# Eight cores: two 16-head attentions whose steps are ordered by a written plan

**Trace summary.** The page is one execution under the profiler, slowest core; times in us unless marked ns, Lnnn a source line. Parts: engine busy times, 40 slices in busy tenths (PEclk is TensorE's granted clock), DMA queues, the critical chain, the costliest instruction groups (busy, mean ns, idle before and its releaser), DMA issues. The chain is left out here.

```text
span 471.5 us, 7382 instructions; the slowest of 8 cores (465.5 to 471.5 us)
## 1 busy us (share of the span) xinstructions
PE 410.0 (87%) x2489; PEld 250.5 (53%) x2489; DVE 296.7 (63%) x743; ACT 233.8 (50%) x451; POOL 117.3 (25%) x178
## 2 busy tenths in 40 slices
PE   5879899999999997778499997788899898997992
PEld 2436555455446544443465563776474454544892
DVE  7389997979447600548888700445859869574533
ACT  1504276767876563440267772447375333322653
POOL 5041504321124222009500000504001365510000
PEclk9877899999999998786599997698979999999898
DMA  5260010000000000013005100790614100000000
GB/s 119 52 148 1 1 36 9 3 6 6 6 8 6 11 2 1 0 37 90 0 1 159 29 6 1 215 284 13 161 28 120 40 0 1 0 1 1 2 1 11
DMA packets 24953, 19.09 MB, mean 40 GB/s; under 512 B 11124, under 2 KB 22484, under 8 KB 24660
## 3 DMA queue, kind: packets, MB, share of 16 engines
q1 hardware_dynamic: 24484, 18.23, 15.5%
q0 software_dynamic: 432, 0.39, 0.3%
HBM read 10.96 MB, written 1.18 MB: 26 GB/s over the span
## 5 line engine op out<-in xcount | busy, mean ns | idle before, releaser
L559 ACT ACTIVATE attn_pr<-psum 128x512 f32<-128x512 f32 (+1 forms) x216 | 112.6, 585 | 55.0 <-PE psum L693 54.0
L681 PE MATMUL psum<-kpad,qp 128*128 128x512 f32 (+3 forms) x256 | 94.4, 436 | 6.5 <-ACT qp L545 2.2
L618 DVE TENSOR_REDUCE attn_mx<-psum 128x1 f32<-128x512 f32 x128 | 82.1, 684 | 14.0 <-PE psum L681 13.6
L693 PE MATMUL psum<-qp,kpad 128*128 128x256 f32 (+3 forms) x320 | 80.1, 341 | 1.4 <-ACT attn_pr L559 1.0
L614 DVE CUSTOM_DVE_ANT_0 psum<-psum,maskq_sb 128x128 f32<-128x128 f32 (+3 forms) x128 | 59.1, 521 | 25.1 <-PE psum L681 24.5
L681 PEld LDWEIGHTS psum<-kpad,qp 128*128 128x128 f32 x256 | 47.7, 206 | 50.4 <-issue 27.6
L693 PEld LDWEIGHTS psum<-qp,kpad 128*128 128x128 f32 x320 | 53.8, 196 | 22.5 <-ACT attn_pr L559 13.0
L706 PE MATMUL psum<-attn_pr,v 128*32 128x256 f32 (+3 forms) x640 | 61.3, 455 | 0.4 <-POOL attn_pr L522 0.2
L515 POOL TENSOR_SCALAR kpad<-kc,rows_sb,onerow_sb 128x512 fp32r<-128x512 f32 x48 | 36.2, 773 | 23.3 <-DMA kc<-khi 23.3
L522 POOL TENSOR_SCALAR_AFFINE_SELECT attn_pr<-attn_pr 128x512 f32<-128x512 f32 x32 | 20.4, 637 | 79.0 <-ACT attn_pr L559 79.0
L130 PE MATMUL psum<-maskq_sb 128*128 128x512 bf16 (+1 forms) x124 | 33.8, 427 | 4.3 <-PEq L67 3.1
(11 more groups left out here) (189 smaller groups left out, 619.2 us busy)
## 6 DMA issues: line engine op xcount, KB each, us to landing
ex_w<-in_w SPq DMA_DIRECT2D x44, 128.0 KB, 3.6
kc<-khi SPq DMA_DIRECT2D x12, 128.0 KB, 2.3
attn_qa<-attn_qa SPq DMA_DIRECT2D x2, 512.0 KB, 4.1
attn_kb<-attn_ka SPq DMA_DIRECT2D x2, 512.0 KB, 4.6
attn_values<-attn_vs SPq DMA_DIRECT2D x2, 512.0 KB, 3.8
ex_w<-attn_values SPq DMA_DIRECT2D x2, 512.0 KB
kc<-klo SPq DMA_DIRECT2D x6, 128.0 KB, 2.3
qp<-qhi SPq DMA_DIRECT2D x6, 128.0 KB, 2.4
```

The costliest lines, as they stand in the source:

```text
L559: act.activation(pr[chunk_no[n, c] % RING][:, j:j + heads, a:a + w], tiles[at % TILES][:, 0:heads * w].rearrange("p (j q) -> p j q", q=w), ...
L618: last_read = dve.reduce_max(dst, w[:, 0:heads * keys].rearrange("p (j k) -> p j k", j=heads), AX.X, negate=True)
L681: last = pe.matmul(w[:, keys * h:keys * h + keys], qp[:, job.g, q:q + P], kpad[:, job.g, j + h, BANK * x:BANK * x + keys], start=True, sto ...
L693: last = pe.matmul(tiles[at % TILES][:, job.at(c, h)], kpad[:, job.g, j + h, P * c:P * c + P], qp[:, job.g, job.q0 + a:job.q0 + job.qw], s ...
```

**Timings so far.**

- median of three runs: 474.29 us
- profiled execution, its own time: 473.25 us
- span of its slowest core: 471.5 us
- TensorE busy, all of the span: 410.0 us (87%)
- VectorE busy: 296.7 us (63%)
- ScalarE busy: 233.8 us (50%)
- GpSimd busy: 117.3 us (25%)

**Task.**

```python
x = L0_attn_x                                   # 2 x 1024 x 128
x = _layernorm(x + _L0_attn_ref(x, ...))        # first attention of the change
x = _layernorm(x + _L0_ffn_ref(x, ...))         # second attention, then experts
x = _layernorm(x + _L1_attn_ref(x, ...))
x = _layernorm(x + _L1_ffn_ref(x, ...))

def _L0_attn_ref(x, Wq, Wk, Wv, Wo, bo):
    ...
    scores = jnp.einsum('bhqd,bhkd->bhqk', q, k)
    causal = jnp.tril(jnp.ones((n, n), dtype=bool))
    scores = jnp.where(causal, scores, -jnp.inf)
    attn = jax.nn.softmax(scores / np.sqrt(HD).astype(np.float32), axis=-1)
    ctx = jnp.einsum('bhqk,bhkd->bhqd', attn, v)
    ...
    return ctx @ Wo + bo
```

**Patch.** The sorted times give way to a string in which each letter takes the next step of its kind: K keys, Q queries, M max, T top, S score, W weigh, O out, R reciprocal, I inverse, U sums, P spread, C pack. The first attention has two late jobs for three, so job 5 divides by DMA and GpSimd. The semaphore of the spread denominators becomes a pair. In the second attention every maximum of job 0 after the first has one dummy matmul of 512 columns ahead of it. The order before, in the same letters, began `KQMMMMKMMQMMMMMMMMT` and ended `T MSMWSMSSRMSWMMMSSMSSWMIUMOSPSWCT SWSSSSWSSSSWUOSPSWCSWWWOUPC` in the first attention. In the second one it began `KKQMMMMMKMKMMMMMMMMMMMMT`.

```diff
@@ -366,53 +366,38 @@
         return self.causal and BANK * x + self.keys(c, x) == self.q0 + P * c + P
 
 
-def attention_steps(jobs, late):
-
-
-    timed, made, last = [], set(), len(jobs) - 1
-    lagging = []
-    for n in range(last + 1):
-        job, done = jobs[n], 0
-
-        total = sum((HG + HG) * job.width(c) for c in job.chunks)
-        for c in job.chunks:
-            for i, (chunk, _, heads) in enumerate(job.tiles):
-                if chunk == c:
-                    timed.append((n + done / total, ("score", n, i)))
-                    done += heads * job.width(c)
-            lagging.append(("weigh", n, c))
-            if len(lagging) > LAG:
-                timed.append((n + done / total, lagging.pop(0)))
-                done += HG * job.width(c)
-                if n and c == LAG - 1:
-                    timed.append((n + done / total, ("out", n - 1, 0)))
-    timed += [(last + 1.1, weigh) for weigh in lagging] + [(last + 1.5, ("out", last, 0))]
-    for n, job in enumerate(jobs):
-        count = len(job.maxima)
-        timed += [(n - 1 + MAX_FROM + (MAX_TO - MAX_FROM) * (i + 0.5) / count, ("max", n, i)) for i in range(count)]
-        timed.append((n - 1 + TOP_AT, ("top", n, 0)))
-        for x in job.halves:
-            if (job.g, x) not in made:
-                made.add((job.g, x))
-                timed.append((n - 2 + KEYS_AT + 0.1 * x, ("keys", job.g, x)))
-        if not job.g:
-            timed.append((n - 2 + KEYS_AT + 0.25, ("queries", 0, job.q0 // BANK)))
-
-        if n <= last - late:
-            timed += [(n + 2 + RECIPROCAL_AT, ("reciprocal", n, 0)), (n + INVERSE_AT, ("inverse", n, 0))]
-        else:
-            timed += [(n + at, (kind, n, 0)) for kind, at in (("sums", 1.6), ("spread", 1.7), ("pack", 1.8))]
-    return [s for _, s in sorted(timed, key=lambda x: x[0])]
-
-
-MAX_FROM, MAX_TO, TOP_AT, KEYS_AT, RECIPROCAL_AT, INVERSE_AT = -0.3, 0.7, 0.8, 0.0, 0.1, 2.6
-LAG = 2
+def attention_steps(jobs, late, plan):
+
+
+    last, made = len(jobs) - 1, []
+    for job in jobs:
+        made += [("keys", job.g, x) for x in job.halves if ("keys", job.g, x) not in made]
+    early, delayed = range(last - late + 1), range(last - late + 1, last + 1)
+    streams = {
+        "K": made,
+        "Q": [("queries", 0, x) for x in sorted({job.q0 // BANK for job in jobs if not job.g})],
+        "M": [("max", n, i) for n, job in enumerate(jobs) for i in range(len(job.maxima))],
+        "T": [("top", n, 0) for n in range(last + 1)],
+        "S": [("score", n, i) for n, job in enumerate(jobs) for i in range(len(job.tiles))],
+        "W": [("weigh", n, c) for n, job in enumerate(jobs) for c in job.chunks],
+        "O": [("out", n, 0) for n in range(last + 1)],
+        "R": [("reciprocal", n, 0) for n in early],
+        "I": [("inverse", n, 0) for n in early],
+        "U": [("sums", n, 0) for n in delayed],
+        "P": [("spread", n, 0) for n in delayed],
+        "C": [("pack", n, 0) for n in delayed],
+    }
+    steps = [streams[letter].pop(0) for letter in plan.replace(" ", "")]
+    assert not any(streams.values())
+    return steps
+
+
 WORK_STEPS = ("max", "top", "inverse", "sums", "spread", "pack")
 WORK, TILES = 4, 3
 RING, OUTPUTS = 3, 4
 
 
-def attention_phase(nc, K, hb, tag, jobs, scale, late, ahead=(), first=False):
+def attention_phase(nc, K, hb, tag, jobs, scale, late, plan, ahead=(), first=False):
 
     ph = Phase(nc, tag)
     kpad, qp, v, rr = hb.kpad, hb.qp, hb.v, hb.rr
@@ -434,12 +419,12 @@
     s_step = ph.sem("vector_step")
     s_mx = ph.sem("half_maxima")
     s_st, s_p, s_pv, s_oe = (ph.sem(x) for x in ("scores", "exp_done", "weighed", "outputs_read"))
-    s_dn, s_rd, s_rr, s_ct = (ph.sem(x) for x in (
-        "denominators_spread", "reciprocals", "reciprocals_back", "context"))
+    s_dn = [ph.sem(f"denominators_spread{i}") for i in range(2)]
+    s_rd, s_rr, s_ct = (ph.sem(x) for x in ("reciprocals", "reciprocals_back", "context"))
     s_ctc = [ph.sem(f"context_packed{i}") for i in range(2)]
     s_ahead = ph.sem("ahead")
 
-    steps, last = attention_steps(jobs, late), len(jobs) - 1
+    steps, last = attention_steps(jobs, late, plan), len(jobs) - 1
     nq = max(job.q0 + job.qw for job in jobs)
     picked = [s for s in steps if s[0] in ("keys", "queries") and not s[1]]
     work = {s: banks.place(n) for n, s in enumerate(s for s in steps if s[0] in WORK_STEPS or s in picked)}
@@ -478,7 +463,7 @@
                     qw = jobs[n].qw
                     sp.wait_ge(s_oe, n + 1)
                     sp.dma_start(dn[:, n % 2, 0:qw // 32],
-                                 oe[n % OUTPUTS][ONE::32, 0:qw].rearrange("j (a f) -> j a f", a=32)).then_inc(s_dn, 16)
+                                 oe[n % OUTPUTS][ONE::32, 0:qw].rearrange("j (a f) -> j a f", a=32)).then_inc(s_dn[n % 2], 16)
                 if kind == "reciprocal":
                     qw = jobs[n].qw
                     sp.wait_ge(s_rd, n + 1)
@@ -625,7 +610,7 @@
                                           mx[:, n % 2, 0:job.qw // P, 1, :], ALU.min).then_inc(s_mx, 1)
                 if kind == "reciprocal":
                     f = jobs[n].qw // 32
-                    dve.wait_ge(s_dn, 16 * (n + 1))
+                    dve.wait_ge(s_dn[n % 2], 16 * (n // 2 + 1))
                     dve.reciprocal(rd[:, 0:f], dn[:, n % 2, 0:f]).then_inc(s_step, 1)
                     if n:
                         dve.wait_ge(s_rr, 32 * n)
@@ -669,6 +654,8 @@
                     w, keys = banks.claim(pe, work[s]), job.keys(c, x)
                     if n + i == 0:
                         K.keep_warm(pe, 14 if first else 5)
+                    elif n == 0 and not first:
+                        K.keep_warm(pe, 1)
                     if i == 0:
                         if job.g:
                             pe.wait_ge(s_qd[job.g - 1], 16 * 3)
@@ -1463,11 +1450,11 @@
                  (K.pb[:], t["pb2"].partition_broadcast(P))]
         for i, (w, b, rank) in enumerate(K.router):
             small += [(w[:], t[f"rw{i}"]), (b[:], t[f"rb{i}"].partition_broadcast(P)), (rank[:], t[f"rank{i}"])]
-        attention_phase(nc, K, hb, "attn0", [Job(g, q0, qw, True) for q0, qw, g in CAUSAL_ORDER], HD ** -0.5, 3, small,
+        attention_phase(nc, K, hb, "attn0", [Job(g, q0, qw, True) for q0, qw, g in CAUSAL_ORDER], HD ** -0.5, 2, CAUSAL_PLAN, small,
                         first=True)
         norm_phase(nc, K, "norm0", hb.X, hb.XT, "context", hb=hb)
         project_phase(nc, K, hb, "project1", 1, K.xto[:])
-        attention_phase(nc, K, hb, "attn1", [Job(g, 0, OWN, False) for g in range(G)], (HD // 2) ** -0.5, 2,
+        attention_phase(nc, K, hb, "attn1", [Job(g, 0, OWN, False) for g in range(G)], (HD // 2) ** -0.5, 2, OWN_PLAN,
                         ex0.loads(t, 0))
         route_phase(nc, K, hb, "route0", K.router[0][0])
         layer0.close()
@@ -1490,6 +1477,23 @@
 
 
 CAUSAL_ORDER = [(0, BANK, 0)] + [(BANK, BANK, g) for g in range(G)] + [(0, BANK, g) for g in range(1, G)]
+
+CAUSAL_PLAN = (
+    "QKKMMQMMMMMMMMMMMMMMMMT "
+    "MMSMKMSMMMSSKSMSMMWMSSMMMMMSMSMMSWMMWMMT "
+    "WMMSSMSMMSOSMSMSMWSMSMKMSSSMMSMSMSSMMWWKSMSSMMSMMMSSMWWMSSMMSMRMSMST "
+    "WWWOMMSSMSMMSSMMKSSWSMSMMKMSSISMMWSSMSMMSMRSMMSSMSMWWWSSSMMSMMSSMMST "
+    "WWWOIMSMMSSMMSMSSMSMSRMSWWSSMSMMSSSMMSWSMSMSMSMMSMSMSSWWWST "
+    "SMSSISMSMSWWSSOMMMSSMSMWWSMSSMMSSMRSMSMT "
+    "SSSWSMSMSMMSMSWWWSMSMSSMSMSSWWOSSSMT "
+    "SMMSIRSWWSSMMMMSSSWWSMOMIMSSSWST "
+    "SSWSRSSWWOSSSUISSWSSSPWWWOCUPC")
+OWN_PLAN = (
+    "KKQMMMMMMKMMMMMMKMKMMMMMT "
+    "MMSSMMSSMSMSMWWWMSMSSMMSSMSMMKWWWSSMMT "
+    "SSMMSWWOSSMSMMMSSMWWWSMSSMMSMSMSMMKKWWSMMSSMRMST "
+    "WWWSSSMMMOSSMSMWWMMSSMIMSSWWMSSMMSSWSSRT "
+    "WWWSOSSUSSSIWWSSSWSSWPSSWSSSWWCWOUPC")
 
 
 def kernel(**inputs):
```

**After the run.** The kernel now needs 5.3% less time.

The changed kernel takes 453.88 us (median of four runs, 448.74 to 456.38) against 476.21 us before (median of four); the ratio is 0.947, with an interval of 0.933 to 0.961. That is 5.3% faster, where 1.5% was forecast and a time of 462.5 to 472 us.

What follows compares the result with a forecast made beforehand. TensorE was taken to bound the middle of both attentions. Gains of 2 us (head), 3.5 us (end), 0.5 us (dummies) and 1 us (grouping, fuller TensorE) sum to 7 us: 474.3 becomes 467.3 us, range 462.5 to 472 us.

Steps and rivals of the forecast that it cites:

- another order of the same matmuls gains nothing there: Middle of both attentions: TensorE sets the pace, 10.00 of 10 us busy at clock 1.00, so reordering gains nothing.
- grouped weighs and a fuller TensorE between 50 and 60 us: Weigh steps in twos and threes, and TensorE better filled from 50 to 60 us, may bring 1 us.
- Head of the first attention: Both key steps first, so VectorE builds its padded keys before any maximum is ready: up to 3 us, 2 us net.
- End of the first attention: One of three late chains of 4.2 us goes, replaced by a selection matmul of about 0.5 us: 3.5 us gained.
- the late division that the forecast named as a danger: Job 5's longer division lands late; this or bunched weighs would cost more than saved, giving 477 us.
- Second attention: VectorE's 6.20 us merge ends with GpSimd's padding, so the first top stays at about 230 us; dummies bring 0.5 us.
- ends as GpSimd ends: Second attention's head: VectorE's merge of the maxima takes 6.20 us and ends as GpSimd finishes 18.09 us of padding.
- The dummies: Second attention's head: they fill TensorE's waits for VectorE, but the clock is probably low again after later idling: 0.5 us.
- The other danger: Bunched weighs hold up the exponentials, so TensorE idles in the middle stretches; this or a late division would give 477 us.

**Why the prediction was wrong.**

The forecast was 467.3 us, 1.5% faster, and the kernel came to 453.88 us, 5.3% faster. The sign was right, the size was off by a factor of three.

**The main cause of the gain is TensorE's list in both attentions: the weighs grouped in twos and threes, and an order of maxima and scores that fits this.** (A weigh multiplies the exponentials by the values.) With the weighs grouped, one late chain less and all maxima, scores and keys in their old order the kernel took 462.25 us (ratio 0.973 to before), half of the gain (a late chain is one job's division by TensorE, VectorE and ScalarE, without DMA); the first attention ended 10.6 us earlier, some 4 us of them the chain's and some 6.6 us the grouping's, an estimate. The new order on top of that brought 9.9 us more. Both are needed for it: with the weighs put back one by one in the new order, and outs and divisions with them, the kernel took 475.22 us, as long as before the change (ratio 1.000, 0.997 to 1.004). Part of the grouping's worth is a fixed price: TensorE pays about 0.35 us each time it turns from whole-array steps to the weighs, which use it in four parts of 32 columns, and back. The first attention has 27 such stays in the weighs for 46, the second 16 for 30, and the time paid for them fell by 8.1 and 5.3 us. In the second attention 16 stays split by a dummy matmul each cost 3.6 us more than the same dummies ahead of the stays.

**The step that failed: "another order of the same matmuls gains nothing there".** The forecast held this for the middle of both attentions, since it read 10.00 of 10 us busy at full clock as an engine full of work. But from the 49th to the 145th of the first attention's 192 score matmuls, with the clock full throughout, the new list took 57.0 us for 64.1. What the busy share hid is this: a matmul of 512 columns is written with 0.39 us and the next one starts 0.23 us behind it, so durations overlap, and gaps of 0.1 to 0.2 us disappear under them. Before the change TensorE needed 92.2 us for the columns of an attention whose TensorE steps lasted 164 us. 17.7 us went to the turns and 15.1 us to waits of mostly 0.1 to 0.7 us, the rest to other steps and the head. The busy time of maxima and weighs fell by 16.6 us over both attentions, with the same columns streamed.

**A term that was far too small: 1 us for grouped weighs and a fuller TensorE between 50 and 60 us.** The time paid for turns fell by 13.4 us over both attentions, and the waits by 7.8 us in the first. The two parts don't simply add up: grouping was worth 12.0 us of the first attention in the old order and 21.2 us in the new one, and the new order 0.7 us without grouping and 9.9 us with it. Some 5.5 us of the 12.0 and some 6 us of the 21.2 are no price of turns: with the weighs apart and two late chains, the selection matmul of a DMA division waits 2.1 to 2.4 us at the end of the attention and TensorE's granted clock is low behind it (0.58 in a stretch of 5 us). Between the 49th and the 145th score matmul, at full clock and without such a wait, grouping gained 2.8 us in the old order and 7.1 us in the new one, and the new order gained nothing without grouping and 4.3 us with it. Why they help each other is only partly shown. TensorE works its list in order, so a step that waits holds up all behind it: with 15 maxima moved from behind the weighs to ahead of them, and not one more turn, the first attention ended 8.0 us later and the waits went from 7.3 to 14.0 us.

**Head of the first attention: right as far as it went.** The forecast was 2 us, since VectorE builds its half of the padded keys while there are no maxima to reduce. The time from the second query matmuls to the maximum behind them went from 2.9 to 0.5 us, and the first score matmul starts 2.1 us earlier. But the order of maxima and scores in the first two jobs brought 3 us more by the 25th, which the forecast did not have: the 41st of the attention's 192 score matmuls starts at 69.9 us for 75.3 us before, at 70.7 us with the weighs put apart again, and at 75.1 us with them together and maxima and scores in the old order. So the early part was worth 5 us, not 2; which of its moved steps brought how much was not tried.

**End of the first attention: the size was right, its condition was missed.** The forecast was 3.5 us for one late chain less. Putting the third chain back into the changed kernel cost 4.0 us. In the old order two chains for three gained nothing: the attention ended 1.4 us later (188.0 for 186.6), as the selection matmul of the job that now divides by DMA waits 2.12 us for its data and the granted clock is low behind it, so that the last twelve score matmuls took 13.3 us for 7.8. That is the late division that the forecast named as a danger, and it came in both lists that had the weighs one by one and two late chains. The changed plan has enough other work ahead of that matmul, which waits for nothing there.

**Second attention: nearly right about its head, wrong in sum.** VectorE's merge of the maxima still lasts until GpSimd's padding is nearly done: it starts at 204.23 us, takes 5.82 us and ends at 210.05, as GpSimd's 18.05 us do on this core, and 0.5 to 1.2 us ahead of GpSimd on the other seven. (Before the change it ended at 229.74 us and GpSimd at 230.23, so the forecast's "ends as GpSimd ends" was 0.5 us off.) The page "GPSIMD Engine Reference" of the Trainium skill says under Specifications that VectorE instructions with two SBUF inputs contend with GpSimd for its SBUF interfaces; the merge reads two such inputs, and the trace agrees (the shortest of the eight merges before the change takes 0.17 us, this one 6.20), while the reductions from PSUM kept their 0.68 us throughout. The dummies lift the clock to 0.89 in the stretch in which TensorE waits and it is 0.76 in the next, and they bring 0.2 us (83.6 us without them, 83.4 with), which is less than the cores differ among themselves. The first score matmul came 0.5 us earlier in the stage, as much as was forecast for the dummies, but it did so without them too: that 0.5 was luck. The stage gained 7.0 us. Some 2.5 us of it are the granted clock at the stage's end, low on seven of eight cores before and less so after, and why it falls there on some cores was not tried; about 4 us are the grouping and the order.

**The other danger did not come.** Grouped weighs were to hold up the exponentials, and with a late division bring 477 us. ScalarE's waits for scores in both attentions fell instead, from 54.0 to 36.6 us.

**What to carry to other kernels.**

Where steps of different array tilings alternate on TensorE, count the turns and price one from the starts of neighbouring matmuls; then group, as long as the buffers allow it. Judge TensorE by the distance from start to start against the columns, and not by its busy share, which was 10.00 of 10 here in stretches that held turns and waits. In a list that an engine works in order, move a step only together with what stands behind it: one part of a good order, taken alone, may be worth nothing. When a TensorE step that needs a DMA's data moves, look at the granted clock behind it too: a wait of 2.1 us and the low clock behind it made twelve score matmuls and what stands among them 5.5 us longer here.

**What the runs showed of the hardware that was not expected.**

- A turn to the weighs' tiling and back costs 0.35 us in three pieces (0.13 ahead, 0.14 in the last weigh, 0.12 behind, less the usual 0.02 each), none of which the page shows as idle time of the matmul engine. Some of it shows at the weight loads, as 20.2 us of idle time ahead of the loads of 32 maxima right behind a stay.
- Among maxima and scores at full clock, the interval behind one with a wait of over 0.15 us was 0.12 us beyond its columns (median of 123 places before the change, 142 after), for 0.02 us elsewhere: a short wait costs more than itself.
- Dummies raised the granted clock (0.89 for 0.50 without them in the same stretch), and it was 0.76 in the stretch behind the 6.74 us in which TensorE then waited for the merge.
- A wait of 2.1 us for a DMA near the end of the first attention, in the old order with two late chains, was followed by a low granted clock on all eight cores, and 32 matmuls took 1.94 us for 1.08. The changed kernel's wait of 2.2 us in the middle of more work was followed by a low clock on two cores of eight.
